# 1/rms of the queries as the scale of the masked minimum, through a DRAM scratch, and the rotation as two 512-wide products

**Profile.** How to read it: one execution, slowest core, us unless ns; L and a number is a source line. 1 busy time by engine, 2 the same in 40 slices (tenths; PEclk the granted TensorE clock), 3 DMA queues, 4 the chain that set the end, 5 groups by cost and what they waited for, 6 DMA issues and landing times.

```text
span 200.9 us, 3514 instructions; the slowest of 8 cores (195.9 to 200.9 us)
## 1 busy us (share of the span) xinstructions
PE 175.7 (87%) x961; PEld 138.9 (69%) x961; DVE 138.6 (69%) x460; ACT 124.6 (62%) x438; POOL 121.9 (61%) x142
## 2 busy tenths in 40 slices
PE   7399699499989989999989899989998939987993
PEld 2195698399767767888866688767776818765862
DVE  1646877846848985968598867848469899495502
ACT  2036658479696577689774759777767582828320
POOL 1302664777786799697877978776858668170000
PEclk9859999979999999999999999999999996999999
DMA  5990847002000404050404041040003000030001
GB/s 110 268 297 24 287 118 228 0 18 90 0 0 0 151 14 150 7 160 0 157 7 153 3 157 49 4 130 32 2 0 108 0 0 0 2 103 2 3 0 52
DMA packets 5810, 14.47 MB, mean 72 GB/s; under 512 B 672, under 2 KB 1568, under 8 KB 5792
## 3 DMA queue, kind: packets, MB, share of 16 engines
q1 hardware_dynamic: 5504, 13.86, 22.6%
q10 hardware_dynamic: 288, 0.39, 0.6%
HBM read 13.99 MB, written 0.26 MB: 71 GB/s over the span
## 4 chain that ended last, share of the span: by engine, by line
DVE 28%; PE 23%; POOL 22%; issue 12%; ACT 11%; DMA 3%; DVEq 0%; ACTq 0%; POOLq 0%
POOL probs L1220 9%; POOL q_rstd L1207 6%; PE bank_o L505 5%; DVE rope_b L740 5%; ACT probs L1031 5%; DVE rope_a L739 4%; DVE probs L779 4%; POOL wf_raw L1224 4%; DMA x_sb<-in_x 3%; PE bank_t L381 3%; PE bank_t L488 3%; PE bank_y L520 2%; DVE k_b L713 2%; DVE k_a L712 2%; POOL k_rstd L1194 1%
## 5 line engine op out<-in xcount | busy, mean ns | idle before, releaser
L1031 ACT ACTIVATE probs<-probs,exp_bias 128x448 f32<-128x448 f32 (+3 forms) x64 | 34.2, 536 | 35.1 <-DVE exp_bias L779 35.0
L1220 POOL TENSOR_SCALAR probs<-probs,inv_sum 128x448 f32<-128x448 f32 (+7 forms) x60 | 37.9, 643 | 18.2 <-DVE inv_sum L791 18.2
L505 PE MATMUL bank_o<-pT,v_sb 128*128 128x512 f32 (+3 forms) x128 | 37.2, 434 | 1.1 <-ACT pT L1043 1.1
L505 PEld LDWEIGHTS bank_o<-pT,v_sb 128*128 128x128 f32 x128 | 23.1, 190 | 14.2 <-issue 9.2
L520 PE MATMUL bank_y<-wo_sb,oT 128*128 128x256 f32 x128 | 30.3, 380 | 0.6 <-DVE y_sb L850 0.6
L1213 POOL TENSOR_TENSOR rope_a<-rope_a,rope_b 128x512 f32<-128x512 f32 x15 | 19.3, 1284 | 15.9 <-DVE rope_b L740 15.9
L739 DVE SCALAR_TENSOR_TENSOR rope_a<-bank_q,q_rstd,cq 128x128 f32<-128x128 f32 x56 | 19.3, 344 | 13.9 <-POOL q_rstd L1207 13.9
L779 DVE CUSTOM_DVE_ANT_0 probs<-bank_s,maskf 128x448 f32<-128x448 f32 (+3 forms) x64 | 28.3, 449 | 0.8 <-PE bank_s L347 0.8
L1043 ACT ACTIVATE pT<-bank_t 128x512 f32<-128x512 f32 (+1 forms) x48 | 24.8, 519 | 2.6 <-PE bank_t L488 2.6
L488 PE MATMUL bank_t<-given,probs 128*128 128x128 f32 x160 | 25.5, 276 | 0.0
L520 PEld LDWEIGHTS bank_y<-wo_sb,oT 128*128 128x128 f32 x128 | 23.1, 190 | 3.4 <-issue 1.0
(11 more groups left out here) (129 smaller groups left out, 362.5 us busy)
## 6 DMA issues: line engine op xcount, KB each, us to landing
wq_raw<-in_wq SPq DMA_DIRECT2D x8, 512.0 KB, 4.8
wo_sb<-in_wo SPq DMA_DIRECT2D x8, 512.0 KB, 3.9
wf_raw<-in_wf SPq DMA_DIRECT2D x12, 256.0 KB, 3.3
wv_sb<-in_wv SPq DMA_DIRECT2D x1, 512.0 KB, 10.3
given<-in_tables SPq DMA_DIRECT2D x1, 384.0 KB, 7.2
wk_sb<-in_wk SPq DMA_DIRECT2D x1, 384.0 KB, 11.0
x_sb<-in_x ACTq DMA_DIRECT2D x1, 256.0 KB, 5.8
x_sb<-in_x SPq DMA_DIRECT2D x1, 256.0 KB, 5.6
```

What stands on the lines that cost most here:

```text
L505: mm = pe.matmul(bank_o[:, j * P:NB * P], v_sb[:, j, g], p_keys(r, j), start=(j == 0), stop=(j == NB - 1))
L1031: act.activation(p, p, ACT.Exp, bias=exp_bias[:, n % 2, column(i)], scale=-1.0, accum_out=row_sum[:, n % 2, column(i)]).then_inc(exp_done[ ...
L1220: pool.tensor_scalar(p, p, inv_sum[:, n % 2, column(i)], 1.0, ALU.mult, ALU.mult).then_inc(probs_ready[i], 1)
```

**Timings so far.**

- time, median of 3: 201.32 us (201.15 to 202.56)
- profiled execution: 202.7 us; span of its slowest core (core 6) 200.9 us
- spans of all cores: 195.9 to 200.9 us; granted clock 0.966 to 0.991
- busy share: PE 87%, DVE 69%, ACT 62%, POOL 61%
- chain that ended last, by engine: DVE 28%, PE 23%, POOL 22%, issue 12%, ACT 11%, DMA 3%
- `q_power` (L1207) in that chain starts at: 59.90, 70.33, 79.08, 88.09, 97.67, 108.10, 116.87, 125.87, 146.66, 158.31 us
- one `q_power`: 1044 ns (128x4)
- one rotation product (L739, L740): 344 and 342 ns (128x128), x56 each
- fastest kind of load, issue to landing: 3.3 us (wf_raw, 256 KB)

**Reference program.**

```python
xn = _layernorm(x)
q = (xn @ Wq).reshape(b, s, 32, 128)
k = (xn @ Wk).reshape(b, s, 4, 128)
q = w_q * (q * rsqrt(mean(q * q) + EPS))      # RMS norm of each head
k = w_k * (k * rsqrt(mean(k * k) + EPS))
q = q * cos + rotate_half(q) * sin            # rotation; the same for k
scores = q @ k.T * HD ** -0.5                 # causal mask, softmax
out = (softmax(scores) @ v) @ Wo
x = x + out + ffn(xn)                         # ffn: gelu(gate) * up, fp8 products
```

**Modification.** For units 2 and above the rotation multiplies the projected queries by the tables alone, in two 512-wide products, and no longer waits for the power. The power writes one of four slots of q_rstd; SyncE stores the slot (128 rows x 4 heads) to a DRAM scratch, waits for it, and reads it back in four transfers, one for each head, so that the value of head h and row (i, r) lands in partition h * 32 + r, column i: the rows of the score tiles. The masked minimum takes that column as its scale.

```diff
+    NS = 4
-        q_rstd = sb("q_rstd", [P, 2, HU])
+        q_rstd = sb("q_rstd", [P, NS, HU])
+        q_scale = sb("q_scale", [P, NS, NB])
+        rstd_bounce = nc.dram_tensor("rstd_bounce", (NS, P, HU), F32).ap()
 # SyncE
+            def spread_scales(u):
+                if not RT <= u < NU:
+                    return
+                k = u % NS
+                sp.wait_ge(q_pow, u + 1)
+                if u >= RT + NS:
+                    sp.wait_ge(q_spread[k], 64 * ((u - RT) // NS))
+                sp.dma_start(rstd_bounce[k], q_rstd[:, k]).then_inc(q_bounced[k], 16)
+                sp.wait_ge(q_bounced[k], 16 * ((u - RT) // NS + 1))
+                if u >= NS:
+                    sp.wait_ge(min_done[1], u - NS + 1)
+                for h in range(HU):
+                    rows = rstd_bounce[k].rearrange("(i r) h -> h r i", r=G)[h]
+                    sp.dma_start(q_scale[h * G:(h + 1) * G, k], rows, allow_slow_non_contiguous=True).then_inc(q_spread[k], 16)
             load_own()
+            spread_scales(2)
+            spread_scales(3)
             for t in range(NP):
                 if WFR <= t + 2 < NWF:
                     load_wf(t + 2)
                 if t % 2 == 0 and t // 2 + 4 < NQ:
                     load_wq(t // 2 + 4)
                 if t % 2 == 1 and 2 <= (t + 1) // 2 < NWO:
                     load_wo((t + 1) // 2)
+                spread_scales(t + 4)
 # VectorE, q_rotate
+                if u >= 2:
+                    dve.wait_ge(qT_ready, u - 1)
+                    bank = q_bank(u)[:].rearrange("p (h a d) -> p h a d", h=HU, a=2)
+                    a, b = (t[:, u % 2].rearrange("p (h a d) -> p h a d", h=HU, a=2) for t in (rope_a, rope_b))
+                    c, s = (t[:, u % RT].rearrange("p (a d) -> p a d", a=2).unsqueeze(1).broadcast_to([P, HU, 2, D // 2]) for t in (cq, sq))
+                    dve.tensor_tensor(a, bank, c, ALU.mult)
+                    dve.tensor_tensor(b, bank[:, :, ::-1], s, ALU.mult).then_inc(q_rope, 1)
+                    return
                 dve.wait_ge(q_pow, u + 1)
-                if u >= 2:
-                    dve.wait_ge(qT_ready, u - 1)
 # VectorE, masked_min
+                scale = 1.0
+                if n >= RT:
+                    dve.wait_ge(q_spread[n % NS], 64 * ((n - RT) // NS + 1))
+                    scale = q_scale[:, n % NS, i:i + 1]
-                                         scale=1.0, scalar=NO_MIN, op0=ALU.add, op1=ALU.min,
+                                         scale=scale, scalar=NO_MIN, op0=ALU.add, op1=ALU.min,
 # GpSimd, q_power
-                if u >= 2:
-                    pool.wait_ge(q_rope, u - 1)
-                pool.tensor_tensor(q_rstd[:, u % 2], q_meansq[:, u % 2], neg_half[:], ALU.pow).then_inc(q_pow, 1)
+                if u >= NS + RT:
+                    pool.wait_ge(q_bounced[u % NS], 16 * ((u - RT) // NS))
+                elif u >= NS:
+                    pool.wait_ge(q_rope, u - NS + 1)
+                pool.tensor_tensor(q_rstd[:, u % NS], q_meansq[:, u % 2], neg_half[:], ALU.pow).then_inc(q_pow, 1)
```

More of the change, by code:

```diff
@@ L215, in build @@
         v_ready, v_copied = sem("v_ready"), sem("v_copied")
+        q_bounced, q_spread = sems("q_bounced", NS), sems("q_spread", NS)
         q_ready, q_rope, q_sq, q_ms, q_pow = sem("q_ready"), sem("q_rope"), sem("q_sq"), sem("q_ms"), sem("q_pow")
@@ L730, in q_rotate @@
                     dve.wait_ge(q_tables_made, 1)
-                dve.wait_ge(q_pow, u + 1)
                 if u >= 2:
                     dve.wait_ge(qT_ready, u - 1)
+                    bank = q_bank(u)[:].rearrange("p (h a d) -> p h a d", h=HU, a=2)
[4 more added lines that the diff above has]
+                    return
+                dve.wait_ge(q_pow, u + 1)
                 for h in range(HU):
                     at = slice(h * D, (h + 1) * D)
-                    src, rstd = q_bank(u)[:, at], q_rstd[:, u % 2, h:h + 1]
+                    src, rstd = q_bank(u)[:, at], q_rstd[:, u, h:h + 1]
                     dve.scalar_tensor_tensor(rope_a[:, u % 2, at], src, rstd, cq[:, u % RT], ALU.mult, ALU.mult)
```

**Predicted.** The prediction took a GpSimd-VectorE loop through 1/rms to set the pace from 61 to 135 us, with TensorE the limit after the change. Gains of 2.5 + 1.7 + 0.8 = 5.0 us; forecast 196.3 us, range 193.0 to 199.8.

**Outcome.** The kernel now needs 2.6% less time.

The kernel takes 196.56 us, median of 4 runs (196.03 to 196.88), against 201.6 us before; the ratio is 0.974, 95% interval 0.970 to 0.979. Forecast were 196.3 us, 193.0 to 199.8. The profiled execution took 196.51 us; its cores span 189.4 to 194.7 us (195.9 to 200.9 before), and the slowest is core 6 again. In some executions of the experiments several cores of a die ran at a lower granted clock; times and ratios leave these out where nothing else is said, and where it befell a profiled execution the rows are from a core that it spared.

What follows compares the result with a forecast made beforehand.

Steps and rivals of the forecast that it cites:

- the loop set the pace: From about 61 to 135 us, GpSimd's normalising, adds and 1/rms alternate with VectorE's rotation, minima and inverse sum, setting the pace.
- The rotation gets 0.75 us shorter: Rotation for units 2 and above: eight products of 2.15 us become two 512-wide ones, 1.4 us together, 0.75 us less each.
- TensorE then becomes the limit: From 61 to 135 us, once 1/rms leaves the loop, TensorE limits the gain to 2.5 of its 4.6 idle us.
- 61 to 135 us: Steady stretch: 2.5 of TensorE's 4.6 idle us come back, the largest term of the sum.
- 148 to 176 us: VectorE is busy 24.31 of 28 us, TensorE idles 4.9 us; two rotations there are worth about 1.7 us.
- The start: Where rotations of units 2 to 4 still alternate with the keys: perhaps 0.8 us gained.
- The scratch is hidden: Store and reads between power and minimum take about 7 us, against more than one turn of 9 us: no cost.
- The way to a slower kernel: Slow 4-byte reads or late SyncE queue: 14 minima wait some 1 us each, about 210 us; slower by over 1%, chance 0.08.

**Why the prediction was right, and where it wasn't.**

**The main cause** is a loop across two engines: GpSimd's 1/rms, VectorE's rotation that waits for it, VectorE's minima and inverse sum, and GpSimd's normalising, which comes ahead of the next 1/rms. The change takes 1/rms out of it, and shortens the rotation in it. A second power of 1.0 us put into the kernel before lengthened the stretch from unit 0 to unit 11 (from the first product of probabilities and values to the twelfth) from 105.7 to 116.9 us, about 1.0 us for each of its eleven steps. In the changed kernel the same instruction cost 2.9 us where the granted clock stayed at 1.00, and up to 4.6 us on the other cores; most of the 2.9 us lies in the two steps that also rotate keys, where the power is still on the path. With the wait taken out and the rotation left as eight products the stretch was 100.95 us, the changed kernel's 100.97. So of the 5.0 us between the medians about 4.7 come from this stretch. The forecast that the loop set the pace held. How much the wait alone is worth stays open, since those eight products took 1.67 us instead of 2.15.

**"The rotation gets 0.75 us shorter" was true in itself but isn't a second gain.** It went from 2.15 to 1.29 us. But eight products of together 1.67 us, without the wait, were as fast as the change, and the two wide products with the wait kept had 101.8 us in the stretch, 3.9 of the 4.7 us. The two gains don't add: once the loop is short enough, other chains end later. The prediction capped its sum with TensorE's idle time, and therefore didn't add them up.

**"TensorE then becomes the limit" is the step that failed.** With a pass of the query projection left out, 0.47 us less per unit, the changed kernel's stretch fell by 1.2 us, not by some 5. Three of its eleven steps follow TensorE (from unit 3 to 5 and from 7 to 8, 0.46 to 0.47 us less each). The two steps with keys follow VectorE's rotation of the keys and the queue on GpSimd behind it, and they take back what the step ahead of them gains; the first and the last three don't follow TensorE's load either. The amount was close: 61 to 135 us gave back 2.7 us of TensorE's idle time (from 74 less 69.36 to 74 less 72.06) where 2.5 were forecast, though not because TensorE was the limit everywhere. Nor did its 95% busy share before the change mean that it was near to setting the pace: the same pass left out of the kernel before moved the stretch from 105.7 to 105.6 us. The Trainium skill, "Perfetto Trace Analysis", section "Identifying the Most-Contended Engine", says that the busy share of matmuls is not a good measure of how close a kernel is to its roofline; these runs show that it doesn't tell which engine sets the pace either.

**148 to 176 us was oversized.** Forecast were 1.7 us from two rotations there. From unit 11 to unit 15 the eight cores took 35.24 us on average before and 34.75 after: 0.5 us. Where the granted clock stayed at 1.00 there, two cores took 34.64 us before and three 34.28 to 34.32 after: 0.3 us. The chain that ended last after the change runs there through VectorE's work on the feed-forward part (some 5 of the 28 us), ScalarE, and matmuls at the lower clock, and no longer through the power and the rotation. The gap was filled by steps that the sum had left out or set lower: unit 9 to 11 gave 0.8 us, unit 2 to 9 gave 3.3 us where 2.5 were forecast. That the total came out within 0.3 us of the measured time is therefore in part luck: one term too large and others too small.

**The start** was put at 0.8 us; units 0 to 2 gave 0.6 us (17.06 to 16.45 us). Ahead of unit 0 nothing can be read, since the cores differ by 5 us there.

**The scratch is hidden,** as forecast: about 7 us were estimated for the way, 7.5 us were measured, and the minimum came 8 us later still. The way to a slower kernel, minima that wait for their scales, did not show: from 61 to 176 us VectorE's waits have 0.4 us in one place ahead of a minimum.

**What to carry to other kernels.**

When an engine waits for another one that waits for it in turn, price the loop by lengthening it: one more copy of the suspected instruction shows whether the time follows it in full, and the busy shares don't show that. When one part of a change is put back, read in the trace that it has its old length again: here a constant in place of a column of 1/rms made the eight products shorter. Two cuts in the same loop are not added up; count the gain to where the next chain ends, and look for that chain step by step, because it differs from step to step. A factor that is constant along a row can be applied late, and then even a slow way (here 7.5 us through DRAM) costs nothing if a whole turn lies between.

**What the runs showed of the hardware that was not expected.**

**A scale read from a column costs VectorE more than a constant.** The masked minimum in the changed kernel, rows by form (busy us, mean ns of one | idle before), the units with a column as the scale and those with the constant 1.0:

```profile
L813 DVE CUSTOM_DVE_ANT_0 probs<-bank_s,maskf,q_scale 128x448 f32<-128x448 f32 x7 | 4.7, 678 | 0.0
...
L813 DVE CUSTOM_DVE_ANT_0 probs<-bank_s,maskf,q_scale 128x64 f32<-128x64 f32 x7 | 1.9, 275 | 0.0
...
L813 DVE CUSTOM_DVE_ANT_0 probs<-bank_s,maskf 128x448 f32<-128x448 f32 x1 | 0.6, 612 | 0.0
...
L813 DVE CUSTOM_DVE_ANT_0 probs<-bank_s,maskf 128x64 f32<-128x64 f32 x1 | 0.2, 214 | 0.0
```

61 and 66 ns more. Against the kernel before, where all 64 minima have the constant (618 and 213 ns, means of eight), it is 60 and 62 ns, and 60 to 71 ns over all eight widths; for 56 minima that is about 3.5 us of VectorE, paid out of what the shorter rotation saved. Whether it lies on the path wasn't tried. The eight products of the rotation show the same: 344 and 342 ns with the column 1/rms (kernel before), 279 and 278 with the constant 1.0 (eight products without the wait).

**The same work was granted two clocks.** After the change, from the weighted values of unit 11 on, in steps of 2.5 us. Columns as in rows 3. Core 4:

```profile
150.90:153.40 2.50, 0.73 (x5) 0.31 (x4) 2.11 (x9) 1.95 (x7) 0.80 (x2) 1.00 0.12 1
153.40:155.90 2.50, 1.22 (x9) 1.10 (x10) 2.43 (x6) 1.80 (x5) 2.50 (x3) 1.00 0.00 0
155.90:158.40 2.50, 2.50 (x16) 1.90 (x15) 2.40 (x4) 0.62 (x2) 2.33 (x4) 1.00 0.00 0
```

Core 6, same point of the program:

```profile
154.27:156.77 2.50, 0.73 (x5) 0.31 (x4) 2.11 (x9) 1.95 (x7) 0.81 (x2) 1.00 0.03 0
156.77:159.27 2.50, 1.23 (x6) 1.00 (x7) 2.43 (x6) 1.38 (x5) 2.50 (x3) 0.60 0.09 1
159.27:161.77 2.50, 2.50 (x12) 2.31 (x11) 2.40 (x4) 1.04 (x2) 2.33 (x4) 0.50 0.00 0
```

TensorE was busy for the same 0.73 us in the step ahead on both, after a busy stretch, and stayed at 2.4 GHz on core 4 but fell to 1.2 GHz (0.50) on core 6. From unit 11 to unit 15 core 4 took 34.28 us and core 6 36.15 us. The three cores without such a fall there took 34.28 to 34.32 us, the five with one 34.57 to 36.15. Why one core got it and the other didn't stays open.
